# Two attentions over 16 items: a third score bank in the second, other banks for transposes and maxima, new work tables in both

**Profile.** The page is one execution under the profiler, slowest core; times in us unless marked ns, Lnnn a source line. Parts: engine busy times, 40 slices in busy tenths (PEclk is TensorE's granted clock), DMA queues, the critical chain, the costliest instruction groups (busy, mean ns, idle before and its releaser), DMA issues.

```text
span 1758.2 us, 43005 instructions
## 1 busy us (share of the span) xinstructions
PE 1462.4 (83%) x12951; PEld 683.6 (39%) x12951; DVE 1275.1 (73%) x2480; ACT 1128.9 (64%) x1749; POOL 793.8 (45%) x1598
## 2 busy tenths in 40 slices
PE   3477777777777775589999999999999999999996
PEld 2254544444444453223333333333333333333332
DVE  6366656666766653488888888888888888888881
ACT  3355554554555542147878778787877877787875
POOL 5356667665666643414334333433433443343322
PEclk9599999999999986679999999999999999999999
DMA  6345455454544531211312322221232222223211
GB/s 186 104 140 173 154 168 174 144 171 153 180 153 155 174 119 60 87 49 59 95 54 73 96 81 75 69 90 57 69 99 75 80 62 91 65 70 100 67 41 36
DMA packets 173750, 182.36 MB, mean 104 GB/s; under 512 B 21184, under 2 KB 165480, under 8 KB 173680
## 3 DMA queue, kind: packets, MB, share of 16 engines
q1 hardware_dynamic: 170608, 173.07, 31.9%
q0 software_dynamic: 3072, 8.39, 1.7%
HBM read 96.20 MB, written 83.89 MB: 102 GB/s over the span
## 4 chain that ended last, share of the span: by engine, by line
PE 45%; ACT 8%; issue 3%; DVE 3%; POOL 0%; ACTq 0%; DVEq 0%; POOLq 0%
PE ctxp L755 13%; PE sc L690 12%; ACT prob L872 6%; PE bankB L831 4%; PE mx L700 3%; PE bankB L814 3%; PE bankA L842 2%; PE bankA L814 1%; PE bankT L814 1%; PE bankA L831 1%; ACT ctxT L896 1%; PE bankB L842 1%; PE bankT L842 1%; DVE mf L938 1%; DVE part_k L964 1%
## 5 line engine op out<-in xcount | busy, mean ns | idle before, releaser
L872 ACT ACTIVATE prob<-sc,unfit_f 128x512 f32<-128x512 f32 x1024 | 656.1, 686 | 180.8 <-PE sc L690 177.6
L938 DVE TENSOR_REDUCE mf<-mx 128x1 f32<-128x512 f32 x1024 | 668.1, 684 | 122.1 <-PE mx L700 116.2
L690 PE MATMUL sc<-qstack,kstack 58*128 58x512 f16 x1024 | 350.2, 386 | 25.7 <-ACT prob L872 17.8
L700 PE MATMUL mx<-kstack,qstack 56*128 56x512 f16 x1024 | 359.3, 393 | 6.0 <-DVE mf L938 6.0
L755 PE MATMUL ctxp<-prob,vp 128*32 128x512 f32 x2048 | 274.5, 608 | 1.5 <-ACT prob L872 1.2
L872 ACT ACTIVATE prob<-sc,unfit_a 128x512 f32<-128x512 f32 x256 | 172.2, 690 | 120.1 <-PE sc L692 120.0
L690 PEld LDWEIGHTS sc<-qstack,kstack 58*128 58x128 f16 x1024 | 80.7, 93 | 356.9 <-ACT prob L872 271.8
L1082 POOL TENSOR_SCALAR msmall<-mf 128x16 f32<-128x16 f32 x128 | 34.9, 272 | 357.5 <-DVE mf L938 269.8
L940 DVE TENSOR_REDUCE mf<-mx 128x4 f32<-128x512 f32 x256 | 168.2, 678 | 15.3 <-PE mx L702 15.1
L1093 POOL CAST ctxh<-ctxn 128x256 f16<-128x256 f32 x128 | 51.6, 403 | 213.2 <-DVE ctxn L957 211.8
L692 PE MATMUL sc<-qstack,kstack 58*128 58x128 f16 x1024 | 100.5, 225 | 31.6 <-DVE mf L940 14.7
(11 more groups left out here) (259 smaller groups left out, 2365.2 us busy)
## 6 DMA issues: line engine op xcount, KB each, us to landing
kstack<-k_stack SPq DMA_DIRECT2D x256, 96.0 KB, 2.3
qstack<-q_stack SPq DMA_DIRECT2D x256, 96.0 KB, 2.3
q_stack<-part_q SPq DMA_DIRECT2D x64, 256.0 KB, 2.2
k_stack<-part_k SPq DMA_DIRECT2D x64, 256.0 KB, 2.4
res<-h_rows SPq DMA_DIRECT2D x32, 512.0 KB, 4.2
pe_t<-in_c_pe SPq DMA_DIRECT2D x16, 512.0 KB, 5.5
h_rows<-emb_t SPq DMA_DIRECT2D x16, 512.0 KB, 3.0
q_stack<-part_q SPq DMA_DIRECT2D x64, 128.0 KB, 2.1
```

The costliest lines, as they stand in the source:

```text
L690: return mm(to[:], kstack[rows, g, jj, t * P:(t + 1) * P], qstack[rows, g, jj, :], start=True, stop=True)
L700: return mm(to[:], qstack[rows, g, jj, t * P:(t + 1) * P], kstack[rows, g, jj, :], start=True, stop=True)
L872: nc.scalar.activation(prob[:, at, :], sc[k % 2][:], ACT.Exp, scale=unfit[fam][:, 0:1]).then_inc(s["exp_done"], 1)
L938: ins = nc.vector.tensor_reduce(to[:, t, j:j + 1], mx[k % 2][:], AX.X, ALU.max, negate=True)
```

**Timings so far.**

- median of 3 runs: 1761.2 us (1749.32 to 1762.54)
- profiled execution: 1759.96 us, span 1758.2 us
- TensorE busy: 1462.4 us, 83% of the span
- VectorE / ScalarE / GpSimd busy: 73% / 64% / 45%
- chain that ended last: TensorE 45%, ScalarE 8%, issue 3%, VectorE 3%

**Computes.**

```python
h = emb[x] + positions                       # (16, 512, 256)
# first attention: batch and sequence axes are read as (T=16, B=512):
# each of the 512 positions attends over the 16 sequences
h = h + attn(layernorm(h))                   # q, v: DoRA linears; k: a plain one; softmax; out linear
# second attention: each sequence attends over its own 512 positions
y = layernorm(h)
pooled = y.mean(axis=1)                      # gate: top 2 of 8 experts per sequence
q, k, v = svd_moe(y, q), svd_moe(y, k), svd_moe(y, v)   # W = main + U[idx] S[idx] V[idx], weighted by the gates
ctx = softmax(q @ k.T) @ v
h = h + svd_moe(ctx, o)
```

**Patch.** In the second attention bank `T` becomes a third bank for score blocks: blocks go round three banks, and TensorE waits for the exponential of the block that last used the bank instead of the block two before. Everything that went through `T` there (contexts, rows of the maxima, `k0`, `wk`) now shares `A` and `B` with the projections. In the first attention the score blocks keep two banks, and the assignment of work to `T`, `A` and `B` is another. All tables of work of both attentions are new; the work itself is the same.

```diff
+EXTRA = {False: None, True: 'sc'}
...
-BANKS = {False: dict(x="T", m="T", q0="A", k0="B", ct1="B", o0="B", o1="A", wo="A", q1="A", k1="B", ct0="B", v0="A", v1="B", t0="A", t1="B", wq="T", wk="B", wv="A", pl="T"),
-         True: dict(x="T", m="T", q0="B", k0="T", ct1="A", o0="B", o1="A", wo="B", q1="A", k1="B", ct0="B", v0="B", v1="B", t0="A", t1="B", wq="A", wk="T", wv="A", pl="A")}
+BANKS = {False: dict(x="A", m="T", q0="A", k0="T", ct1="A", o0="A", o1="T", wo="T", q1="B", k1="A", ct0="T", v0="T", v1="B", t0="A", t1="B", wq="B", wk="A", wv="B", pl="B"),
+         True: dict(x="B", m="B", q0="A", k0="B", ct1="A", o0="A", o1="B", wo="A", q1="A", k1="B", ct0="B", v0="A", v1="B", t0="A", t1="A", wq="B", wk="A", wv="A", pl="A")}
 FIRST = dict(
-    PE="""0:pv/-1/3.0,m/0/1 1:x/-1/3,q1_/1/0 2:q1/1/0,ct1/-1/0 3:o0_/-1/0,o0/-1/0 4:o1_/-1/0,o1/-1/0,m/0/2,pv/0/0.0 5:k1_/1/0
-    6:k1/1/0,x/0/0 7:v0_/1/0 8:pv/0/1.0,m/0/3 9:v0/1/0,x/0/1 11:v1_/1/0,v1/1/0 13:m/1/0,pv/0/2.0
-    14:ct0/0/0,t0/2/0,x/0/2,t1/2/0 15:q0_/2/0,k0_/2/0,pl/-1/0,q0/2/0,k0/2/0""",
-    DVE="""0:m/0/1,x/-1/3 2:pns/2/0,q1/1/0 3:o0/-1/0,o1/-1/0 4:m/0/2,lns/-1/0 6:x/0/0 7:pna/2/0 8:k1/1/0,m/0/3 9:v0/1/0,x/0/1
-    11:lna/-1/0,m/1/0 12:v1/1/0 14:x/0/2,pl/-1/0 15:q0/2/0,k0/2/0""",
-    ACT="""0:pv/-1/3.0 2:q1/1/0,ct1/-1/0 4:pv/0/0.0 5:k1/1/0 8:xs/2/0,pv/0/1.0 13:hs/-1/0 14:pv/0/2.0,ct0/0/0,t0/2/0,t1/2/0
-    15:q0/2/0,k0/2/0""",
-    POOL="""1:cs/-1/3 2:mh/0/2 6:vc/0/3,nm/0/0 7:mh/0/3 8:cs/0/0,xs/2/0,cs/0/1 10:mh/1/0 11:pg/3/0 12:rb/0/0 13:hs/-1/0
-    15:vc/1/0,vc/1/1,vc/1/2,cs/0/2,mh/1/1,pa/3/0""",
-    SP="""0:md/0/1 1:sr/0/3 3:sw/1/0 4:sr/1/0 5:md/0/2,ps/2/0 7:rs/0/0 8:prep/3/0 9:sr/1/1,md/0/3,md/1/0,sw/1/1,st/-1/0 13:sr/1/2
-    15:s2/-1/0""",
+    PE="""0:q1_/1/0,pv/-1/3.0 1:m/0/1,x/-1/3 2:v0_/1/0 3:v0/1/0,q1/1/0,ct1/-1/0 5:m/0/2,o0_/-1/0,o0/-1/0,o1_/-1/0,o1/-1/0
+    6:k1_/1/0 7:k1/1/0,pv/0/0.0,v1_/1/0 8:pv/0/1.0 9:m/0/3 10:x/0/0,v1/1/0 11:x/0/1,pv/0/2.0,pl/-1/0 12:t0/2/0,t1/2/0
+    13:m/1/0,x/0/2 14:k0_/2/0,k0/2/0,q0_/2/0 15:q0/2/0,ct0/0/0""",
+    DVE="""1:m/0/1,x/-1/3 3:pns/2/0,v0/1/0 4:m/0/2,q1/1/0 5:o0/-1/0,o1/-1/0,lns/-1/0 7:k1/1/0,lna/-1/0 8:pna/2/0 9:m/0/3,x/0/0
+    10:v1/1/0 11:x/0/1,pl/-1/0 12:m/1/0,x/0/2 14:k0/2/0 15:q0/2/0""",
+    ACT="""0:pv/-1/3.0 3:q1/1/0,ct1/-1/0 7:k1/1/0,pv/0/0.0 8:hs/-1/0 10:xs/2/0,pv/0/1.0 11:pv/0/2.0 12:t0/2/0,t1/2/0 13:k0/2/0
+    14:q0/2/0 15:ct0/0/0""",
+    POOL="""0:cs/-1/3 1:vc/0/3 3:mh/0/2 4:nm/0/0 6:mh/0/3,rb/0/0 9:hs/-1/0,xs/2/0 10:mh/1/0,pg/3/0,cs/0/0 11:cs/0/1,cs/0/2
+    12:vc/1/0,vc/1/1 15:mh/1/1,pa/3/0,vc/1/2""",
+    SP="""0:sw/1/0,sr/0/3,md/0/1 1:sr/1/0 2:ps/2/0 4:rs/0/0 6:md/0/2 8:sr/1/1 9:prep/3/0,sw/1/1 12:md/0/3 13:sr/1/2,md/1/0
+    14:st/-1/0 15:s2/-1/0""",
 )
 SECOND = dict(
-    PE="""1:m/0/1 3:pv/-1/3.3 5:x/-1/3 7:pv/0/0.0 9:pv/0/0.1 11:q0_/1/0 12:q0/1/0 13:pv/0/0.2 15:k0_/1/0,k0/1/0 17:pv/0/0.3,m/0/2
-    19:ct1/-1/0 20:x/0/0 21:o0_/-1/0 23:pv/0/1.0 25:pv/0/1.1,o0/-1/0 27:o1_/-1/0,o1/-1/0 29:wo_/0/0,wo/0/0 30:pv/0/1.2
-    31:wv_/1/0 32:wv/1/0 33:pv/0/1.3 35:m/0/3 37:pv/0/2.0 39:x/0/1 41:q1_/1/0 43:pv/0/2.1 44:pv/0/2.2 45:q1/1/0
-    47:k1_/1/0,k1/1/0 49:pv/0/2.3 51:m/1/0,ct0/0/0 53:pv/0/3.0 54:wq_/2/0 55:wq/2/0,x/0/2 56:pv/0/3.1 57:wk_/2/0,wk/2/0
-    59:v0_/1/0,v0/1/0 60:pv/0/3.2 62:v1_/1/0 63:v1/1/0,t0/2/0,t1/2/0""",
-    DVE="""2:m/0/1 11:x/-1/3 13:q0/1/0 16:k0/1/0 17:m/0/2 24:x/0/0 25:o0/-1/0 28:o1/-1/0 31:wo/0/0 33:wv/1/0 35:m/0/3 41:x/0/1
-    47:q1/1/0 49:k1/1/0 52:m/1/0 55:x/0/2 56:wq/2/0 57:wk/2/0 59:v0/1/0 62:v1/1/0""",
-    ACT="""3:pv/-1/3.3 4:pv/0/0.0 6:pv/0/0.1 12:q0/1/0 13:pv/0/0.2 15:k0/1/0 17:pv/0/0.3 19:ct1/-1/0 22:pv/0/1.0 28:pv/0/1.1
-    31:pv/0/1.2 33:pv/0/1.3 36:pv/0/2.0 39:pv/0/2.1 45:q1/1/0 47:k1/1/0 48:pv/0/2.2 51:pv/0/2.3 55:pv/0/3.0,ct0/0/0
-    58:pv/0/3.1 60:pv/0/3.2 63:t0/2/0,t1/2/0""",
-    POOL="""7:cs/-1/3 9:vc/0/3,mh/0/2 12:uv/1/0 16:uo/0/0 25:mh/0/3 28:wsv/1/0 31:cs/0/0 34:cs/0/1,wso/0/0 46:uk/2/0
-    47:mh/1/0,uq/2/0 48:wsk/2/0 49:rb/0/0 51:cs/0/2 55:mh/1/1 59:wsq/2/0 63:vc/1/0,vc/1/1,vc/1/2""",
-    SP="""0:md/0/1 1:sr/0/3 4:sw/1/0 7:prep/2/0 23:sr/1/0 24:md/0/2 29:md/0/3 33:rs/0/0 38:sr/1/1 42:st/-1/0 45:sw/1/1 46:md/1/0
-    54:sr/1/2""",
+    PE="""1:pv/-1/3.3 3:m/0/1,q0_/1/0 5:q0/1/0 7:x/-1/3 9:pv/0/0.0 11:pv/0/0.1 12:k0_/1/0 14:k0/1/0 15:ct1/-1/0 17:pv/0/0.2
+    18:pv/0/0.3 20:o0_/-1/0,m/0/2 22:o0/-1/0 23:o1_/-1/0 24:pv/0/1.0 26:o1/-1/0,wv_/1/0 28:pv/0/1.1 29:wv/1/0,k1_/1/0
+    31:k1/1/0 32:q1_/1/0,q1/1/0 34:pv/0/1.2 36:x/0/0 37:pv/0/1.3 39:m/0/3 40:pv/0/2.0 42:wq_/2/0,wq/2/0,v0_/1/0 44:x/0/1
+    45:v0/1/0 47:pv/0/2.1,pv/0/2.2 49:pv/0/2.3 51:wo_/0/0 52:wo/0/0,v1_/1/0 53:v1/1/0,t0/2/0 54:pv/0/3.0 56:m/1/0,t1/2/0
+    57:x/0/2 59:pv/0/3.1 61:wk_/2/0,wk/2/0,ct0/0/0 63:pv/0/3.2""",
+    DVE="""3:m/0/1 9:x/-1/3 12:q0/1/0 18:k0/1/0 20:m/0/2 22:o0/-1/0 26:o1/-1/0 29:wv/1/0 32:k1/1/0 36:x/0/0 39:m/0/3 40:q1/1/0
+    42:wq/2/0 45:x/0/1 46:v0/1/0 52:wo/0/0 53:v1/1/0 55:m/1/0 59:x/0/2 61:wk/2/0""",
+    ACT="""2:pv/-1/3.3 9:q0/1/0,pv/0/0.0 10:pv/0/0.1 12:pv/0/0.2 14:k0/1/0 16:ct1/-1/0 20:pv/0/0.3 23:pv/0/1.0 29:pv/0/1.1
+    30:k1/1/0 31:pv/0/1.2 37:pv/0/1.3 38:q1/1/0,pv/0/2.0 41:pv/0/2.1 47:pv/0/2.2 50:pv/0/2.3 52:pv/0/3.0 54:t0/2/0
+    56:pv/0/3.1,t1/2/0 57:pv/0/3.2 63:ct0/0/0""",
+    POOL="""4:cs/-1/3 7:uv/1/0 13:mh/0/2 15:uk/2/0 21:mh/0/3 29:vc/0/3 35:uo/0/0 36:uq/2/0 38:wsv/1/0 39:wsq/2/0,cs/0/0 40:mh/1/0
+    41:vc/1/0 44:vc/1/1,vc/1/2 48:cs/0/1 50:wso/0/0 52:mh/1/1 57:rb/0/0,cs/0/2 59:wsk/2/0""",
+    SP="""2:sr/0/3 4:md/0/1 5:prep/2/0 13:sw/1/0,sr/1/0 19:md/0/2 27:rs/0/0 35:st/-1/0 38:md/0/3,sw/1/1 43:sr/1/1 47:md/1/0
+    48:sr/1/2""",
 )
...
+def turns(blocks, banks):
+
+    order = [i % banks for i in range(blocks)]
+    if order[-1] == order[0]:
+        order[-1] = 1
+    back = [next(d for d in range(1, blocks + 1) if order[i - d] == order[i]) for i in range(blocks)]
+    return order, back
+
...
+        self.score_bank, self.score_back = turns(4 * self.blocks, 3 if EXTRA[second] == "sc" else 2)
+        self.max_bank, self.max_back = turns(4 * self.blocks, 3 if EXTRA[second] == "mx" else 2)
...
+        scores = sc + [bank["T"]] if EXTRA[second] == "sc" else sc
+        maxima = mx + [bank["T"]] if EXTRA[second] == "mx" else mx
...
-                    for x in operands:
-                        pe.wait_ge(free[ph.bank_of[x]], value(use(x)))
+                    for b in sorted({ph.bank_of[x] for x in operands}):
+                        last_use = lambda m: max(ph.use[x, m, 0] for x in operands if ph.bank_of[x] == b)
+                        if b != ph.bank_of[kind]:
+                            pe.wait_ge(free[b], value(last_use))
+                        else:
+                            assert last_use(2) < ph.use[kind, 2, 0]
...
-                    to = sc[k % 2]
+                    to = scores[ph.score_bank[g * NB + k]]
...
-                    to = mx[k % 2]
+                    to = maxima[ph.max_bank[g * NB + k]]
...
-                    block_no = lambda m: slot(m + dm, g) * NB + k
-                    if not isinstance(m, int) or block_no(m) > 1:
-                        pe.wait_ge(s["max_done"], value(lambda m: block_no(m) - 1))
+                    last_read = lambda m: slot(m + dm, g) * NB + k + 1 - ph.max_back[g * NB + k]
+                    if not isinstance(m, int) or last_read(m) > 0:
+                        pe.wait_ge(s["max_done"], value(last_read))
...
-                    block_no = lambda m: slot(m, g) * NB + k
-                    if not isinstance(m, int) or block_no(m) > 1:
-                        pe.wait_ge(s["exp_done"], value(lambda m: block_no(m) - 1))
+                    last_read = lambda m: slot(m, g) * NB + k + 1 - ph.score_back[g * NB + k]
+                    if not isinstance(m, int) or last_read(m) > 0:
+                        pe.wait_ge(s["exp_done"], value(last_read))
...
-                    rows = bank["T"][0:2 * GH, :].bitcast(F16)
+                    rows = bank[ph.bank_of["m"]][0:2 * GH, :].bitcast(F16)
...
-                        last = nc.tensor.transpose(bank["T"][:, i * P:(i + 1) * P], ctxS[:, i * P:(i + 1) * P], ident[:])
-                    last.then_inc(ready["T"], 1)
+                        last = nc.tensor.transpose(bank[ph.bank_of["x"]][:, i * P:(i + 1) * P], ctxS[:, i * P:(i + 1) * P], ident[:])
+                    last.then_inc(ready[ph.bank_of["x"]], 1)
...
-                    nc.scalar.activation(prob[:, at, :], sc[k % 2][:], ACT.Exp, scale=unfit[fam][:, 0:1]).then_inc(s["exp_done"], 1)
+                    nc.scalar.activation(prob[:, at, :], scores[ph.score_bank[g * NB + k]][:], ACT.Exp, scale=unfit[fam][:, 0:1]).then_inc(s["exp_done"], 1)
...
-                    nc.vector.tensor_copy(mrow[:], bank["T"][0:2 * GH, :].bitcast(F16)[:, 0:TOK]).then_inc(free["T"], 1)
+                    nc.vector.tensor_copy(mrow[:], bank[ph.bank_of["m"]][0:2 * GH, :].bitcast(F16)[:, 0:TOK]).then_inc(free[ph.bank_of["m"]], 1)
...
```

(25 more changed lines are left out.)

**Predicted.** The prediction took the first attention as bound by dependencies in table order, no engine full, and the second by TensorE, busy 958 of 1020 us. 1761 - 40 - 20 gave about 1700 us, between 1650 and 1755.

**After the run.** New time over old: 0.952, so faster.

| | before | after |
|---|---|---|
| median | 1761.4 us (1749.32 to 1762.54) | 1675.5 us (1670.26 to 1676.16) |
| ratio | | 0.952, 95% interval 0.948 to 0.957 |
| start to ScalarE's first scaling of the second stage (end of the first attention and gate) | 706.2 us | 695.2 us |
| from there to the end | 1052.0 us | 978.6 us |
| an item of the first attention in the middle | 37.8 or 40.5 us | 38.1 us, a few 39.2 us |

A forecast was written before the change was run, and what follows sets the result against it.

The forecast's parts named there:

- A third score bank lets TensorE ride over ScalarE's copies: Second attention: with a third score bank TensorE rides over ScalarE's copies; waits for the exponential were 12.5 us.
- The forecast's next step: Second attention: VectorE, busy 831 of 1020 us and keeping two banks, becomes the next to hold TensorE.
- 20 us, about a third of the idle time: Second attention: gain of 20 us, about a third of TensorE's 62 us idle in 1020 us.
- the rival: Both stages: two shared banks serialise projections, turned contexts, maxima; 1.2 us per item, no gains: 1799 us; chance of slower 0.11.
- About 40 us: First attention, whole stage: about half to two thirds of the 69 us of waits gained, some returning as other waits.
- three waits of TensorE, 69 us: First attention: TensorE's stalls at pooling product (32.2 us), turned maxima (25.3 us) and output projection (11.5 us), in 480 us.
- GpSimd's low half no longer follows directly on the residual bias: First attention: the new table separates these GpSimd instructions, giving room before the pooling product's wait of 32.2 us.

**Why the prediction was right, and where it wasn't.**

The kernel was forecast at 1700 us, from 40 us of gain in the first attention and 20 us in the second, and it took 1675.5 us, a ratio of 0.952 (0.948 to 0.957), within the range of 1650 to 1755 us. The direction and rough size held. Both terms were mis-sized, in opposite ways: the first attention and the gate gave 11 us (706.2 to 695.2 us), the rest 73 us (1052.0 to 978.6 us). That the sum came within 25 us is in part luck, since one error took back half of the other.

**The main cause is an item of the second attention, 57.3 us instead of 61.8 us, and it takes table and bank together.** Four kernels in which the work of bank `T` lies on `A` and `B`, shared out anew for each table, part the two; the kernel before, with `T` still in use, took 61.8 us:

| item of the second attention | two score banks | three score banks |
|---|---|---|
| old table | 63.5 us (kernel 1781.2) | 62.0 us (1759.1) |
| new table | 59.7 us (1715.5) | 57.3 us (1675.5) |

Giving up `T` cost 1.7 us of an item (61.8 to 63.5), the new table gained 3.8 us, and the third bank 2.4 us more: 4.5 us in all, which in 16 items is nearly the whole of the 73 us. The larger part is the order of the work, not the bank; which entries of the new table bring it wasn't tried. Under the old table the third bank gained 1.5 us and did not quite pay for the bank that it took away (62.0 against 61.8 us). That kernel's 1759.1 us, a ratio to the kernel before of 1.000 (0.999 to 1.002), holds the gain of the new first attention, 12.6 us, and a loss of 11.9 us behind it.

**"A third score bank lets TensorE ride over ScalarE's copies"** was right. With two score banks under the new table TensorE had one wait left that matters, 14.3 us in 840 us for the exponential, of which 13.2 us stood behind ScalarE's copies of `hnT` and its scaling of `part_k`; with three banks it was 0.2 us. With the third bank given to the maxima, the item took 59.7 us, as with two of each: what is scarce is the bank that ScalarE frees, though VectorE is the busier reader. The forecast's next step, that VectorE would then hold TensorE, didn't come: TensorE waited 0.3 us for the maxima in 860 us.

**"20 us, about a third of the idle time" of 62 us** is the step that failed in the second attention. It took the idle time as the most that there is and the busy time as fixed. In 840 us of the middle, TensorE's busy and idle time come to 58.9 and 2.9 us an item before (800.2 and 39.8 us over 61.8 us items) and 57.1 and 0.2 us after (837.2 and 2.8 us over 57.3). The idle time went nearly whole, 2.7 us, and 1.8 us more came out of what counted as busy, at the same instructions and a granted clock of 1.00. The Trainium skill (Trainium Kernel Development and Optimization, Performance Expectations) calls matmul busy time a bad metric for how close a kernel is to roofline, because matmuls are pipelined; this trace agrees with those 1.8 us.

**That transposes and maxima, crowded on two banks, could cost the gain** was the rival, put at 1.2 us an item. Its price is real when the table isn't made for it: 1.7 us an item, and 37 us from the start of the second stage to the end (1088.6 against 1052.0 us), in the kernel with two score banks, the old table and all work on `A` and `B`. Under the new table no wait for a bank is left above 0.2 us in the middle of the stage, and the rival didn't come.

**"About 40 us" from the first attention** was the other wrong term: 11 us. The forecast summed three waits of TensorE, 69 us, and took half or more of them as gain. They did go (32 us of the pooling product to none among the large ones, 25 us of the turned maxima to 4 us), but they were not what held an item. An item is held by a cycle through GpSimd's program order: GpSimd's inverse root, VectorE's normalisation of the output rows, ScalarE's cast of them, GpSimd's low half and the rest of GpSimd's work up to the split of the last contexts, 30.3 us in all; then come the turned contexts, the copy on ScalarE, the output projection and the statistics, 7.8 us, and the next inverse root: 38.1 us, the time of an item. New room in front of TensorE's waits couldn't shorten that cycle. The new tables even put two waits into it, 1.55 and 1.48 us of GpSimd for ScalarE's casts in front of its low halves, where it had next to none before. "GpSimd's low half no longer follows directly on the residual bias" was wrong as well: nothing stands between them in GpSimd's order.

**The slow normalisation lies in this cycle.** The residual bias on GpSimd, 2.5 us long, stands beside the normalisation of the output rows, whose four instructions take 3.50 us instead of 1.48. With the bias cut to a sixteenth of its columns (the kernel leaves the rest of it out) the stretch from the inverse root to the low half fell from 7.14 to 5.12 us, the rest of the cycle stayed, an item took 36.1 us and the kernel 1642.3 us instead of 1675.5. With the whole bias moved to a later place, still inside the cycle, that stretch was as short, but the bias's own 2.3 us came in behind it: the item took 38.4 to 39.5 us and the kernel 1681.6 us. The normalisation of the embedded rows, 0.8 us instead of 0.4, is slowed too; it was only parted from GpSimd together with other moves, so its price is not shown.

Where the 11 us themselves come from wasn't tried. By the traces 5.6 us lie between the first and the fourteenth item (498.0 to 492.4 us for 13 items): the short items got no shorter, 37.8 and then 38.1 us, but those of 40.5 us are gone. The rest lies in the last items and the gate.

**Two other tempting reasons for the small gain don't hold.** TensorE's wait for the maxima rose to 56 us; moves that took it to 13 us gave items of 38.8 to 39.7 us and a kernel of 1686.6 us. And TensorE's clock, 0.89 against 0.95, rose to 0.96 when its stalls were filled with repeated work, with 1680.8 us as the time and items of mostly 39.2 us. The repeated work takes time itself, so this run doesn't price the clock alone; it shows that a higher clock did not shorten an item.

**What to carry to other kernels.**

When a stage has no full engine, look for the cycle before adding up waits: follow one instruction to itself an item later and see on which in-order engine most of the time between is spent; only what shortens that chain counts, and moving work inside it does not. Follow it through the other engines too: here the 2 us to be had were on VectorE, in an instruction that its neighbour on GpSimd slowed. A buffer taken from one use and given to another paid here only with an order of work made for the new assignment; price the two by a table of four kernels. In a stage where TensorE reads as 94% busy, as here, the idle time is not a bound for the gain.

**What the runs showed of the hardware.**

- VectorE's `tensor_scalar` from SBUF to SBUF (128x256, f32) takes 0.40 us by itself and up to 2.44 us beside GpSimd's `tensor_tensor` of 2.49 us; reductions from PSUM stayed at 0.68 us in all versions. When GpSimd's instruction was moved away, the mean fell from 930 to 424 ns. The Trainium skill (SBUF — State Buffer, SBUF: two separate sides) says that VectorE, in its 2-port modes or with two inputs in SBUF, and GpSimd share a port pair, and that whoever starts first holds it for the whole instruction; in which mode `tensor_scalar` ran here no trace shows. The trace agrees in that the last normalisation of the item shown above ends at 322.57 us, 0.14 us after its neighbour.
- TensorE's clock fell behind such stalls, within an item of the first attention. The kernel after, four stretches of 4 us (clock third from the end): TensorE works 1.6 of 4 us in the first, still at 2.4 GHz; in the second and third the granted clock is 0.58 and 0.57, which is 1.2 GHz for most of the time; TensorE works 3.93 us of the third, and in the fourth the clock is 2.4 GHz again.

```profile
320.00:324.00 4.00, 1.61 (x32) 1.09 (x25) 4.00 (x6) 1.25 (x2) 2.45 (x2) 1.00 0.86 267
324.00:328.00 4.00, 1.57 (x16) 0.87 (x14) 3.76 (x7) 2.59 (x5) 2.52 (x2) 0.58 0.18 61
328.00:332.00 4.00, 3.93 (x44) 3.02 (x44) 2.40 (x6) 1.08 (x2) 2.42 (x4) 0.57 0.35 100
332.00:336.00 4.00, 3.97 (x55) 2.62 (x54) 2.35 (x6) 3.09 (x4) 3.07 (x4) 1.00 0.24 67
```
